# Reordering the input stage of a fused training, mixture and attention kernel

**Profile.** How to read it: one execution, slowest core, us unless ns; L and a number is a source line. 1 busy time by engine, 2 the same in 40 slices (tenths; PEclk the granted TensorE clock), 3 DMA queues, 4 the chain that set the end, 5 groups by cost and what they waited for, 6 DMA issues and landing times. The chain is left out here.

```text
span 363.2 us, 6761 instructions; the slowest of 8 cores (362.7 to 363.2 us)
## 1 busy us (share of the span) xinstructions
PE 347.0 (96%) x2182; PEld 285.1 (79%) x2182; DVE 259.5 (71%) x654; ACT 225.4 (62%) x525; POOL 198.7 (55%) x206
## 2 busy tenths in 40 slices
PE   7998899999999989999999999999999988999997
PEld 7775678888888888778888888879797756778876
DVE  4788797778785854789787768565567957768735
ACT  2679775766685556577567658455732658767612
POOL 2424668777788226357777788916761314342500
DMA  6200000000000020000000000004300000000000
GB/s 148 79 0 1 2 0 2 1 1 3 0 2 0 0 68 1 2 0 2 1 1 2 1 2 0 3 0 174 119 0 2 1 2 0 3 2 2 2 2 15
DMA packets 6987, 5.83 MB, mean 16 GB/s; under 512 B 1060, under 2 KB 6438, under 8 KB 6824
## 3 DMA queue, kind: packets, MB, share of 16 engines
q1 hardware_dynamic: 6948, 5.39, 5.1%
q10 hardware_dynamic: 4, 0.00, 0.0%
HBM read 5.26 MB, written 0.13 MB: 15 GB/s over the span
## 5 line engine op out<-in xcount | busy, mean ns | idle before, releaser
L1159 POOL TENSOR_TENSOR g_dgl<-g_dg,g_dgh 128x512 fp32r<-128x512 f32 x28 | 36.3, 1296 | 21.7 <-ACT g_dgh L1227 21.7
L1159 POOL TENSOR_TENSOR g_dul<-g_du,g_duh 128x512 fp32r<-128x512 f32 x32 | 41.5, 1297 | 5.4 <-ACT g_duh L1221 5.4
L1159 POOL TENSOR_TENSOR g_hl<-work,g_hh 128x512 fp32r<-128x512 f32 x32 | 41.5, 1296 | 3.2 <-ACT g_hh L1240 3.2
L1207 ACT ACTIVATE work<-g_G 128x512 f32<-128x512 f32 x30 | 18.0, 601 | 36.6 <-PE g_G L67 36.5
L1491 DVE TENSOR_TENSOR g_hTl<-g_H,g_hTh 128x512 fp32r<-128x512 f32 x31 | 21.4, 689 | 17.7 <-ACT g_hTh L1234 17.6
L2128 POOL TENSOR_SCALAR t_pr<-t_pr,t_rinv 128x512 f32<-128x512 f32 (+1 forms) x32 | 18.3, 585 | 28.2 <-DVE t_rinv L2322 28.2
L1470 DVE SCALAR_TENSOR_TENSOR work<-work,g_G 128x512 f32<-128x512 f32 x30 | 20.4, 680 | 12.4 <-ACT work L1207 9.5
L1227 ACT ACTIVATE g_dgh<-g_dg 128x512 fp32r<-128x512 f32 x32 | 20.3, 633 | 10.0 <-DVE g_dg L1521 10.0
L1521 DVE TENSOR_TENSOR g_dg<-g_B,g_w 128x512 f32<-128x512 f32 x32 | 21.8, 681 | 4.1 <-PE g_B L67 4.1
L2316 DVE CUSTOM_DVE_ANT_0 t_pr<-t_S,mask 128x512 f32<-128x512 f32 (+1 forms) x32 | 17.5, 548 | 7.9 <-PE t_S L74 7.7
L1234 ACT ACTIVATE g_hTh<-g_H 128x512 fp32r<-128x512 f32 x31 | 18.8, 606 | 7.0 <-PE g_H L1343 7.0
(11 more groups left out here) (436 smaller groups left out, 1107.2 us busy)
## 6 DMA issues: line engine op xcount, KB each, us to landing
raw_wqkv<-in_w_qkv SPq DMA_DIRECT2D x1, 1536.0 KB, 7.9
x<-in_x SPq DMA_DIRECT2D x4, 256.0 KB, 4.6
raw_we<-in_We SPq DMA_DIRECT2D x1, 512.0 KB, 6.2
wout<-in_w_out SPq DMA_DIRECT2D x1, 512.0 KB
mask<-in_mask SPq DMA_DIRECT2D x1, 384.0 KB
gv<-in_ttt_gate SPq DMA_DIRECT2D x1, 256.0 KB, 4.2
gv<-in_ttt_val SPq DMA_DIRECT2D x1, 256.0 KB, 4.4
proj<-in_ttt_proj SPq DMA_DIRECT2D x1, 256.0 KB, 4.8
```

Source lines behind the costliest of these rows:

```text
L1159: pool.tensor_tensor(dst, src, high.bitcast(F32), ALU.subtract).then_inc(made, 1)
```

**Starting point.**

| | before |
|---|---|
| Time, median of 3 | 365.36 us |
| Profiled execution, span of the slowest core | 363.2 us |
| Spans of the 8 cores | 362.7 to 363.2 us, granted clock 1.000 on all |
| TensorE busy | 347.0 us (96%) |
| VectorE busy | 259.5 us (71%) |
| ScalarE busy | 225.4 us (62%) |
| GpSimd busy | 198.7 us (55%) |
| First gate product of tile 0 starts | 24.33 us |
| First tanh of tile 0 starts | 25.61 us |

**Task.**

```python
x = x + attn_a(layernorm(x))     # see below
x = x + ffn(layernorm(x))        # top 2 of 8 experts
x = x + attn_b(layernorm(x))     # block-causal attention, 16 heads
x = x + ffn(layernorm(x))

def attn_a(x):
    q, k, v = split(x @ qkv_w + qkv_b)
    # per head of width 8:
    q = q / (norm(q) + 1e-6) * qn_scale + qn_bias
    k = k / (norm(k) + 1e-6) * kn_scale + kn_bias
    for _ in range(2):           # loss = mean((swish(k@gate)*(k@val) @ proj - v)**2)
        grads = grad(loss)(theta)
        theta = theta - 0.1 * newton_schulz(grads)
    h = swish(q @ gate) * (q @ val)
    return h @ proj @ proj_w + proj_b
```

**Modification.** On VectorE the statistics are split from their aggregation, so that those of the next group run while ScalarE takes a root; VectorE norms groups 0, 1 and 3 (group 1 was GpSimd's). The variance's epsilon becomes the bias of ScalarE's root, and the 1e-6 on the lengths becomes an Identity activation with a bias on ScalarE (guard), both in place of VectorE instructions. The weights gate and val are loaded before the narrow columns. TensorE projects group 1 right behind its turn, and turns the first units twice, once for ScalarE (T[0]) and once for VectorE (K[0]), which then need not take turns. The lengths of group 1 are divided ahead of the sums of groups 2 and 3, and the low part of group 0 comes behind the last sum. There are 16 fewer idle products. The copies of the turned proj, its high part and values 1 and 2 go to later slots, and the first rows of tile 0's turn wait for one value copy in place of two.

The diff, without the names of the semaphores and the two new one-column tensors (eps holds the variance's epsilon, tiny 1e-6):

```diff
@@ -660,6 +659,7 @@
         self.ssq = sb("ssq", [P, self.UNITS, RT * QH])
         self.xT0 = sb("xT0", [P, SEQ])
         self.shift = sb("shift", [P, NT])
+        self.eps, self.tiny = sb("eps", [P, 1]), sb("tiny", [P, 1])
 
 
         with ExitStack() as shared:
@@ -701,11 +701,11 @@
         load_x(1)
         sp.dma_start(self.w[:, :], k.a["qkv_w"]).then_inc(f["w"], 16)
         load_x(2)
+        sp.dma_start(k.gv[:, 0:HID], k.a["ttt_gate"]).then_inc(f["gv"], 16)
         load_x(3)
+        sp.dma_start(k.gv[:, HID:2 * HID], k.a["ttt_val"]).then_inc(f["gv2"], 16)
         for n, name in enumerate(("qn_scale", "qn_bias", "kn_scale", "kn_bias")):
             sp.dma_start(self.narrow[:, n:n + 1], column(k.a[name])).then_inc(f["cols"], 16)
-        sp.dma_start(k.gv[:, 0:HID], k.a["ttt_gate"]).then_inc(f["gv"], 16)
-        sp.dma_start(k.gv[:, HID:2 * HID], k.a["ttt_val"]).then_inc(f["gv2"], 16)
         sp.dma_start(k.proj[:, :, :], k.a["ttt_proj"].rearrange("(c p) d -> p c d", p=P)).then_inc(f["proj"], 16)
         sp.dma_start(self.vbias[:, :], column(k.a["qkv_b"][2 * P:3 * P])).then_inc(f["vbias"], 16)
 
@@ -733,6 +733,8 @@
         k, f = self.k, self.s
         ident, ones, bias = k.ident, k.ones, self.bias
         pool.memset(bias[:, :], 0.0).then_inc(f["zero"], 1)
+        pool.memset(self.eps[:, :], LN_EPS).then_inc(f["eps"], 1)
+        pool.memset(self.tiny[:, :], 1e-6).then_inc(f["eps"], 1)
         pool.memset(ones[:, :], 1.0).then_inc(f["cst"], 1)
         pool.memset(ident[:, :], 0.0).then_inc(f["cst"], 1)
         pool.wait_ge(f["cst"], 2)
@@ -747,11 +749,12 @@
         low_row = slice(LOW_ROW, BOTH)
         pool.wait_ge(f["cst"], 4)
         pool.wait_ge(f["bias2"], 1)
+        pool.wait_ge(self.s_xn[0], 1)
         pool.tensor_tensor(self.bias2[low_row, :], bias[low_row, :], self.bias2[low_row, :].bitcast(F32), ALU.subtract).then_inc(f["bias2"], 1)
         pool.wait_ge(f["bias2"], 2)
-        self.norm(pool, 1)
         for n in range(2):
             half = slice(n * HID, (n + 1) * HID)
+            pool.wait_ge(self.s_xn[1 + 2 * n], 1)
             pool.wait_ge(f["gvh"], n + 1)
             pool.tensor_tensor(k.gvl[:, half], k.gv[:, half], k.gvh[:, half].bitcast(F32), ALU.subtract).then_inc(f["gvl"], 1)
 
@@ -760,10 +763,11 @@
         if s == 0:
             pool.wait_ge(f["pTs"], 2)
             pool.tensor_tensor(k.pTl[:, :], k.projT[:, :], k.pTh[:, :].bitcast(F32), ALU.subtract).then_inc(f["pTl"], 1)
-            pool.wait_ge(f["projh"], 1)
-            pool.tensor_tensor(flat(k.projl[:, :, :]), flat(k.proj[:, :, :]), flat(k.projh[:, :, :]).bitcast(F32), ALU.subtract).then_inc(f["projl"], 1)
         elif s in (1, 2, 3):
             self.low_T(pool, s)
+            if s == 1:
+                pool.wait_ge(f["projh"], 1)
+                pool.tensor_tensor(flat(k.projl[:, :, :]), flat(k.proj[:, :, :]), flat(k.projh[:, :, :]).bitcast(F32), ALU.subtract).then_inc(f["projl"], 1)
         elif s == NT + 5:
             self.low_T(pool, self.QUERY)
 
@@ -771,7 +775,7 @@
     def norm_root(self, act, g):
         k = self.k
         act.wait_ge(self.s["var"], g + 1)
-        act.activation(k.rstd[:, self.rows(g)], k.guarded[:, self.rows(g)], ACT.Sqrt).then_inc(self.s["dev"], 1)
+        act.activation(k.rstd[:, self.rows(g)], k.moments[:, self.rows(g), 1], ACT.Sqrt, bias=self.eps[:, :]).then_inc(self.s["dev"], 1)
 
     def norm_shifted(self, act, g):
 
@@ -799,7 +803,11 @@
 
     def length(self, act, i):
         act.wait_ge(self.s["ss"], i + 1)
-        act.activation(self.ssq[:, i, :], self.ssq[:, i, :], ACT.Sqrt).then_inc(self.s["rt"], 1)
+        act.activation(self.ssq[:, i, :], self.ssq[:, i, :], ACT.Sqrt).then_inc(self.s["len"], 1)
+
+    def guard(self, act, i):
+        act.wait_ge(self.s["len"], i + 1)
+        act.activation(self.ssq[:, i, :], self.ssq[:, i, :], ACT.Identity, bias=self.tiny[:, :]).then_inc(self.s["rt"], 1)
 
     def scaled(self, act, i, whole=True, high=True):
 
@@ -830,44 +838,51 @@
             act.dma_start(self.bias[row_of:row_of + 1, :], row("qkv_b")[:, 0:2 * P]).then_inc(f["bias"], 16)
         act.wait_ge(f["cst"], 1)
         act.activation(self.ones_r[:, :], k.ones[0:BOTH, :], ACT.Copy)
+        act.wait_ge(f["eps"], 2)
         self.norm_root(act, 0)
         act.wait_ge(f["bias"], 32)
         act.activation(self.bias2[:, :], self.bias[:, :], ACT.Copy).then_inc(f["bias2"], 1)
         self.keep_xT(act, 0)
         self.norm_root(act, 1)
+        self.high_weights(act, 0, "gv")
+        self.square(act, 0)
         self.norm_root(act, 2)
-        self.square(act, 0)
-        act.wait_ge(f["gv"], 16)
-        act.activation(k.gvh[:, 0:HID], k.gv[:, 0:HID], ACT.Copy).then_inc(f["gvh"], 1)
+        self.keep_xT(act, 1)
+        self.norm_root(act, 3)
+        self.high_weights(act, 1, "gv2")
         self.norm_shifted(act, 2)
-        self.norm_root(act, 3)
-        self.keep_xT(act, 1)
-        self.keep_xT(act, 2)
         self.square(act, 1)
         self.length(act, 0)
-        act.wait_ge(f["pT"], 1)
-        for dst in (k.projT, k.pTh):
-            act.activation(dst[:, :], self.p_bank, ACT.Copy).then_inc(f["pTs"], 1)
+        self.guard(act, 0)
+        self.keep_xT(act, 2)
         self.keep_xT(act, 3)
+        self.length(act, 1)
+        self.guard(act, 1)
         self.square(act, 2)
-        act.wait_ge(f["gv2"], 16)
-        act.activation(k.gvh[:, HID:2 * HID], k.gv[:, HID:2 * HID], ACT.Copy).then_inc(f["gvh"], 1)
-        self.length(act, 1)
         self.scaled(act, 0)
         self.square(act, 3)
         self.length(act, 2)
         self.length(act, 3)
         act.preload_act_table(ACT.Derivative_silu)
 
+    def high_weights(self, act, n, loaded):
+        half = slice(n * HID, (n + 1) * HID)
+        act.wait_ge(self.s[loaded], 16)
+        act.activation(self.k.gvh[:, half], self.k.gv[:, half], ACT.Copy).then_inc(self.s["gvh"], 1)
+
     def scalar_in_slot(self, act, s):
         k, f = self.k, self.s
         if s == 0:
+            self.guard(act, 2)
+            self.guard(act, 3)
             self.take_values(act, 0, "vTa")
+            for dst in (k.projT, k.pTh):
+                act.activation(dst[:, :], self.p_bank, ACT.Copy).then_inc(f["pTs"], 1)
+            self.scaled(act, 1)
+        elif s == 1:
             act.activation(flat(k.projh[:, :, :]), flat(k.proj[:, :, :]), ACT.Copy).then_inc(f["projh"], 1)
+            self.high_rows(act, 0)
             self.take_values(act, 1, "vTa")
-        elif s == 1:
-            self.high_rows(act, 0)
-            self.scaled(act, 1)
         elif s == 2:
             self.scaled(act, 2)
             self.high_rows(act, 1)
@@ -879,6 +894,7 @@
             self.square(act, self.QUERY)
         elif s == NT + 2:
             self.length(act, self.QUERY)
+            self.guard(act, self.QUERY)
 
 
     def turn(self, pe, g):
@@ -893,10 +909,10 @@
         kind, bank = 0 if i == self.QUERY else 1, self.K[i]
         if i == self.QUERY:
             pe.wait_ge(self.s_sw, NT)
-        else:
-            pe.wait_ge(self.s["xTs"], i + 1)
         pe.matmul(bank, self.ones_r[:, :], self.bias2[:, kind * P:kind * P + P].unsqueeze(1).broadcast_to([BOTH, RT, P]),
                   start=True, stop=False)
+        if i < self.QUERY:
+            pe.wait_ge(self.s["xTs"], i + 1)
         for n in range(RT):
             last = pe.matmul(bank[:, n * P:n * P + P], self.xT[i][:, n * P:n * P + P], self.w[:, kind * P:kind * P + P],
                              start=False, stop=(n == RT - 1))
@@ -904,9 +920,9 @@
 
     def values(self, pe, g):
         if g == 0:
+            pe.wait_ge(self.s["kT"], 1)
+        elif g == 1:
             pe.wait_ge(self.s["pTs"], 2)
-        elif g == 1:
-            pe.wait_ge(self.s["unit"], 1)
         elif g == 2:
             pe.wait_ge(self.s["vTa"], 2)
         else:
@@ -918,8 +934,9 @@
         if i in (1, 3):
             pe.wait_ge(self.s["kT"], (i + 1) // 2)
             pe.wait_ge(self.s["kTh"], (i + 1) // 2)
-        for n in range(RT):
-            last = pe.transpose(self.T[i][:, n * P:n * P + P], self.unit[i][:, n * P:n * P + P], self.k.ident[:, :])
+        for bank in [self.T[i]] + [self.K[0]] * (i == 0):
+            for n in range(RT):
+                last = pe.transpose(bank[:, n * P:n * P + P], self.unit[i][:, n * P:n * P + P], self.k.ident[:, :])
         last.then_inc(self.s["turned"], 1)
 
     def turn_back(self, pe, g):
@@ -941,44 +958,44 @@
         k, f = self.k, self.s
         pe.wait_ge(f["cst"], 3)
         idle = lambda bank, count: keep_warm(pe, k.ident[:, :], bank[:, 0:P], count)
-        idle(self.K[0], 15)
+        idle(self.K[0], 11)
         self.turn(pe, 0)
-        idle(self.K[3], 3)
-        pe.wait_ge(f["rep"], 2)
+        idle(self.K[3], 2)
         pe.wait_ge(f["bias2"], 2)
         pe.wait_ge(f["w"], 16)
         self.project(pe, 0)
-        idle(self.K[3], 7)
+        idle(self.K[3], 2)
         self.turn(pe, 1)
```

(93 more changed lines are left out.)

**Predicted.** ScalarE was taken to bound behind the input stage: 2.1 us gained at tile 0's tanh less 1.7 us added on ScalarE left 0.4 us, with a little more behind tile 2, net about 0.5 us less: 364.8 us, range 363.0 to 366.1 us.

**Outcome.** Slower: a run takes 1.2% more time than it did.

The changed kernel takes 369.69 us against 365.27 us (medians of five runs each); the ratio is 1.0117, with a 95% interval of 1.0105 to 1.0130. It is slower by about 4.3 us. Times are medians of all runs of a kernel; ratios, profiles and counts are taken over the undisturbed ones, in which no die was held back as a whole (four of the five after; the fifth took 386.63 us).

What follows compares the result with a forecast made beforehand.

Steps and rivals of the forecast that it cites:

- The gain of the input stage: Input stage, up to tile 0's tanh: that tanh near 23.5 us in place of 25.61 us, 2.1 us gained.
- the norm of group 2 on ScalarE: Input stage, behind the fourth root and second weight copy: expected at about 12.9 us, formerly from 12.15 us.
- the table load: End of the input stage on ScalarE, behind the last length rooted: its end put near 23.0 us.
- ScalarE's added work: Ahead of tile 2's tanh: two copies of the turned proj (0.6 us each) and two guards, 1.7 us together.
- the two guards: On ScalarE, ahead of tile 2's tanh: about 0.25 us each, counted within the 1.7 us added.
- Units 1 and 2 come earlier for TensorE, which may save a little more behind tile 2: TensorE, behind tile 2: a small further saving on top of the 0.4 us left, given no size.
- nothing else behind it: Behind the first slots: the prediction said that nothing changes there.
- The fewer idle products matter only where TensorE was last, and the granted clock is 1.00 in both windows: TensorE in the first two windows: removed idle products matter only where it was last; no size given.
- my sum: Whole kernel: 2.1 us gained less 1.7 us added leaves 0.4 us; net about 0.5 us less.
- The strongest way to the other side: Front gains only 1 us, slots still pay 1.7 us and new waiting: 366.3 us; slower by over 0.2%: 0.21.

**Why the prediction was wrong.**

**The outcome.** I forecast 364.8 us with a range up to 366.1 us, and the kernel takes 369.7 us. The main cause of the measured outcome is that the new order leaves TensorE idle in stretches of 1.4 to 2.1 us, at places where it was idle for at most 1.0 us before. It waits there for VectorE, which itself waits for the values of group 2 (1.82 us), for ScalarE's guards (2.4 us) and, on one core, for a load (1.80 us). This shows in two ways. Every core ends late: cores whose clock never falls end at 364.4 us in place of 362.9 us, and with the values of group 2 put back from slot 2 to slot 1 this 1.5 us was gone. On some cores the granted clock then falls to half, 1.2 of 2.4 GHz, once or twice, at 1.6 to 1.8 us each; the slowest of the eight cores had two falls in every run, and it sets the time. 1.5 us and two falls make 4.9 us on the median of the cores, and 4.5 us from slowest core to slowest core (363.2 to 367.7 us in the profiled executions), against 4.3 us measured. With the group 2 values put back to slot 1, the statistics of the second load behind the norm, and both remaining idle stretches of TensorE filled with idle products, no core of 88 had a fall and the kernel took 365.3 us, the time of before.

**The gain of the input stage was right.** I expected tile 0's first tanh at 23.5 us in place of 25.6 us (the latest core; the eight lay at 25.1 to 25.6 us). On six of the eight profiled cores it came between 23.1 and 23.5 us. On the way, the norm of group 2 on ScalarE started at 13.66 us on core 2, 0.8 us later than I had put it, and the table load ended at 23.35 us in place of 23.0 us, so the close agreement at the end is in part luck.

**ScalarE's added work came out near its size, in part by luck.** I put 1.7 us on the two copies of the turned proj and the two guards, ahead of tile 2's tanh. From tile 0's to tile 2's tanh it took 8.55 us in place of 6.74 us, 1.8 us more. But the four instructions took 1.4 us of ScalarE's time from start to start (24.39 to 24.87 us and 25.44 to 26.39 us on core 2), and another 0.54 us was ScalarE's wait for the values of group 1. With the guards put ahead of the table load, and the values of group 2 and the statistics of the second load put back, that wait was gone, and the distance was 7.60 us.

**The step that failed first: "Units 1 and 2 come earlier for TensorE, which may save a little more behind tile 2", and nothing else behind it.** I had not followed the values of group 2, which the diff moves from slot 1 to the end of slot 2 on TensorE. VectorE copies them in slot 2, ahead of its product for tile 2, and waited 1.82 us for them. TensorE's gate product of tile 3 waits for that product, so the gap from tile 2's tanh to tile 3's grew from 4.41 to 6.32 us. With only these values back in slot 1, unfallen cores ended at 362.9 us, and the 1.5 us were gone. The product was not slower where it stood; it was late for an engine that takes its work in order.

**The step that failed at the larger price: "The fewer idle products matter only where TensorE was last, and the granted clock is 1.00 in both windows".** I read the clock as given, and gave a fall of it no term in the sum. The kernel before kept its clock with single waits of TensorE of up to 1.0 us; the new order has longer ones. In the profiled execution five of the six falls lay near 45 us, behind waits of 1.46, 1.44 and 2.05 us, which all shrank to 0.6 us or less when the values of group 2 were put back, and no profiled execution with these values back has a fall there. The sixth lay in the input stage of core 3, where TensorE was idle for 1.75 us ahead of the first turn.

Two places were left. In slot 0 TensorE waited 1.74 us, since VectorE stood 2.4 us before a guard of ScalarE. Between the first projection and the second turn, where 14 idle matmuls stood before and 4 now, it was idle for up to 0.8 us in the profiled execution of the changed kernel and for up to 1.8 us in those of its edits. Traced falls lie behind both. Four idle products in slot 0 (with the values and the statistics back) took the cores with falls from 15 of 72, 4 of them with two, to 12 of 96, none with two, which is a hint and no proof; 5 more products in the input stage took them to 0 of 88. That the products of the input stage would have been enough without those of slot 0 is not tested. The time above the kernel before was 1.2% with the change, 0.65% with the values put back, 0.5% with the statistics too, 0.3% with slot 0 filled and 0.05% with both places filled.

The Trainium skill, Perfetto Trace Analysis, section "Matmul Optimizations", has the rule: "The matmul engine dynamically scales power based on utilization, so it's important that matmuls execute back-to-back in batches." These traces agree, with 1.6 to 1.8 us for each fall in the changed kernel and 1.2 to 2.1 us over all kernels measured.

**A wait that had no term: the guards.** I counted the two guards as 0.5 us of ScalarE's time and not as something VectorE waits for. VectorE stood 2.4 us for them, with its product for tile 0 behind that wait. With the values and the statistics back, the kernel was no faster than before on its unfallen cores (362.9 us), where my sum had 0.5 us less. With the guards also put ahead of the table load these cores ended at 362.0 us. The two filled places together with these guards I did not run.

**The loss on late cores.** I took the second load of x as there when VectorE came to it. In the profiled execution VectorE waited for it on seven of eight cores, on core 3 for 1.80 us, with the norm of group 0, whose data it had, behind that wait:

```profile
6.75 0.49 DVE L527 BATCH_NORM_STATS2 stats<-x 128x6 f32<-128x128 f32 x2 [1.80 <-DMA x<-in_x]
...
7.35 1.12 DVE L721 TENSOR_SCALAR f_xn<-x,moments,rstd 128x128 f32<-128x128 f32 x4
```

The turn of group 0, which needs this norm, then found TensorE idle:

```profile
8.52 0.66 PE L905 MATMUL g_G<-ident,f_xn 128*128 128x128 f32 x4 [1.75 <-DVE f_xn L721]
```

Tile 0's tanh came at 25.07 us there. With these statistics behind the norm the latest core was at 23.72 us and unfallen cores ended 0.5 us earlier; with the values of group 2 already back, it made no difference to them (362.9 us both times). This is the smaller part.

**The strongest way to the other side** that I had named, a front gain of 1 us only, did not occur. I gave slower a chance of 0.21 by the wrong mechanism.

**What stays open.** Why a fall hits one core and not another with the same idle stretch: all eight profiled cores of the changed kernel have the 1.7 us in slot 0, and none of them fell right behind it, while two cores of the kernel with the values and the statistics put back did. In the input stage of the kernel with slot 0 filled, a core idle for 1.14 us fell and one idle for 1.77 us did not. The runs give counts, and no rule. Core 1 of the changed kernel was late in another way: its tanh came at 25.59 us with no fall on record, and its matmuls ran slow from 7.7 to about 14.8 us. I made no run for that; with the statistics and values back and both idle stretches filled, all eight cores had that tanh at 22.9 to 23.5 us. The kernel with slot 0 filled had two cores of 96 that were 2.7 and 3.6 us late with a mean clock of 1.000, so the count of falls may miss some.

**What to carry to other kernels.**

When an instruction is moved to a later slot, look up who takes its result, and what stands behind the taker on its own engine: an engine in order passes a late operand on to everything behind it. Before idle products are taken out, or a gap is opened by a reordering, list TensorE's idle stretches in the new order, since a clock of 1.00 in the old trace speaks for the old order only. On several cores judge by the slowest: with the values and the statistics put back, only 15 of 72 cores had a fall, but eight of nine runs had one and took over 366 us.

**What the runs showed of the hardware.**

In every window that lies wholly in a clock fall the granted clock is 0.50, nothing between, and the fall ends while TensorE stays busy (2.00 of 2 us in the window of core 3 where the clock comes back). The Trainium skill, TensorE: Matmul & The Clock Gate, section "What's actually happening", has two levels, 1.2 and 2.4 GHz, as seen here. That a fall can follow a single gap of 1.14 us (one traced core) I had not expected, while gaps of 1.00 us in the kernel before and 1.77 us on another core had none behind them.

A matmul at half clock shows in the timeline also: the eight matmuls of the first projection on core 3 take 2.07 us in the fall and 1.16 us on core 2. On core 1 of the changed kernel they take 2.08 us although the windows list a granted clock of 1.00, so the durations have to be read beside the clock:

```profile
10.30 2.08 PE L917 MATMUL g_H<-f_w,f_xT 128*128 128x128 f32 x8
```
